# Bias products of the feed-forward issued beside the gate's feature products, in a delta-rule layer on one core

## The chip, the core and the metric

The kernel runs on one core of a Trainium2 chip. The metric is device time in microseconds (us) from launch to end. Five engines run their own instruction streams and meet only at semaphores: TensorE (PE in the rows; its weight loads are listed as PEld), VectorE (DVE), ScalarE (ACT), GpSimd (POOL) and SyncE (SP), which issues DMAs.

## What is computed

16 sequences of 1024 tokens, 256 wide, 4 heads of 64, all in fp32:

```python
xn = layernorm(x)
q, k, v = silu(causal_dwconv(xn @ Wq)), silu(causal_dwconv(xn @ Wk)), silu(causal_dwconv(xn @ Wv))
beta = sigmoid(xn @ Wb)
delta_out = delta_rule(l2norm(q), l2norm(k), v * beta, k * beta)     # chunks, a state carried along
local_long, local_short = dwconv(v, 64 taps), dwconv(v, 5 taps)
stats = head_stats(local_short, local_long, delta_out, v)            # mean, var, mean |.|, l2
p = floor_and_renorm(softmax((gelu([xn, stats] @ Wg1 + bg1) @ Wg2 + bg2) / softplus(temp)))
o = p0 * local_short + p1 * local_long + p2 * delta_out + p3 * v + static * sigmoid(xn @ Wres + bres) * local_short
og = sigmoid(gelu([xn, head_stats(o), head_stats(v)] @ Wog1 + bog1) @ Wog2 + bog2)
s = (rmsnorm(o * og) * norm_w) @ Wo
g = silu(xn @ W.T + b + (xn @ V_r) @ C.T)                            # the feed-forward
out = x + s * g
```

## The kernel before

Three phases run one after the other: `phase_project` (projections and convolutions of 4 taps), `phase_mix_time` (the long and short convolutions, and the inverses of the 32x32 blocks), and `phase_recur`, which alone is changed and takes the time from about 1120 us to the end.

`phase_recur` goes over the 128 tiles of 128 tokens in 64 pairs. A pair r passes through four stages in four steps that follow each other. In step r the pair r is A (the delta rule with its state), pair r-1 is B (statistics, gate, softmax), pair r-2 is C (weighted sum, feed-forward, output gate), pair r-3 is D (norm, output projection, `out = x + s * g`). Each engine has a function `iteration(A, B, C, D_)` in which the work of a step stands in an order written out by hand; a loop runs two steps per turn (even and odd pairs use other buffers, u = 0 and 1), with four steps ahead of it and five behind. An engine works its list strictly in order, so a wait holds all that stands behind it. SP's list of loads and stores is the same in both kernels.

What the prediction follows, by the names of the functions:

- Delta rule of A, for its tiles a = 0 and 1: `scores`, `merge_cross` and `merge_corner` (products of 32x32 that complete the inverse), `from_state` (needs the grown state), `solve` in two halves b, `predict` (between the halves), `attend`, `grow`. ScalarE copies between them (`take_gram`, `take_cross`, `take_corner`, `take_y`), VectorE makes `residual`, `mask` (the causal mask on the scores), `take_delta`, `grow_state`; on odd steps `grow_state` has one more operation, which clears the state at the end of a sequence.
- Gate of B: `hidden_xn` and `hidden_features` accumulate in one PSUM bank (`hid_ps`); the features are turned by `turn_features` and copied by `take_features`, then come `gate_hidden`, `logits`, `softmax_start`, `exponentials` on GpSimd, `softmax`, and `weigh_short`, `weigh_v`, `join_parts` on GpSimd. The square roots for the features are powers on GpSimd: `roots_of_inputs` and `roots_of_delta`.
- Feed-forward of C: `ffn(C, 0)` and `ffn(C, 1)` each multiply 128 tokens of xn by the weights into their half of the bank `out_ps`, and then add the bias by a product with a contraction of one row: `ones_row` and `b_row` lie at partition 32 of `x_rows` and `w_rows` (L2032 before). The features and their weights lie at partitions 0 to 15 of the same tensors (L2012 before). `ffn_ready` lets ScalarE take the tanh (`ffn_tanh`) and VectorE then make the gate (`ffn_gate`, L1634); after that the bank `out_ps` is used again by `turn_output(D)`, `take_oT`, `project(D)` and `fuse(D)` (L1665), and only then by the next `ffn`.
- Output gate: `output_xn`, `turn_output_features`, `output_features`, `output_logit`.

Each fp32 product shows as two records of PE.

## Time and profile before

| | |
|---|---|
| median of 3 runs | 2767.89 us (2763.1 to 2774.56) |
| profiled execution | 2778.78 us, its span 2777.1 us |
| busy over the span | PE 87%, PEld 65%, DVE 79%, ACT 54%, POOL 67% |
| chain that ended last | PE 50%, DVE 4%, issue 3%, ACT 2%, POOL 1% |
| 1119 to 1245 us | the first steps of the recurrence, granted clock 0.67 |
| 1245 to 2698 us | its full steps, granted clock 1.00 |
| 2698 to 2777 us | the last steps, granted clock 0.70 |

The profiled execution is 10.9 us (0.4%) above the median. A share over the whole span mixes three phases, so the recurrence is read from rows of its own stretch. A PE record of the timeline lasts longer than the distance to the next one, since products are pipelined; the cost of a product on TensorE is the distance from its start to the start of what follows.

### The profile page before, as it was taken

What the parts mean: (1) busy time and instruction counts of PE and PEld (TensorE: products, weight loads), DVE (VectorE), ACT (ScalarE), POOL (GpSimd) and SP (SyncE); (2) the same over time, 40 slices, a digit from 0 to 9 for tenths busy, and PEclk for the clock granted to TensorE, in tenths of its full rate; (3) what the DMA queues carried; (4) which work ended last, traced back from release to release, by engine and by line L of the source; (5) the groups of instructions that cost most, each with busy time, mean ns of one, the idle gap of its engine ahead of it and who ended that gap; (6) DMA issues with size and microseconds to landing.
All of it is one profiled execution on the core that took longest, in us unless ns stands there. A gap on an engine that the chain in (4) does not pass through costs nothing.

```text
span 2777.1 us, 73564 instructions
## 1 busy us (share of the span) xinstructions
PE 2426.0 (87%) x22820; PEld 1805.7 (65%) x22820; DVE 2197.3 (79%) x5766; ACT 1503.1 (54%) x3973; POOL 1863.4 (67%) x1494
## 2 busy tenths in 40 slices
PE   4989999995187755899999999999999999999996
PEld 2544544443177755677777777777777777777774
DVE  5899999995975997367777778777787777777774
ACT  3767777774044323345565555655556555565552
POOL 2565666655888870267777777777777777777775
PEclk9999999997589977589999999999999999999996
DMA  9555555555999976334444444444444444444431
GB/s 333 176 172 171 174 172 177 181 168 168 278 254 285 257 199 185 78 72 102 95 103 108 99 99 95 102 108 101 98 94 102 108 104 96 93 102 108 106 87 38
DMA packets 643090, 391.99 MB, mean 141 GB/s; under 512 B 425209, under 2 KB 591810, under 8 KB 636866
## 3 DMA queue, kind: packets, MB, share of 16 engines
q1 hardware_dynamic: 613458, 332.03, 45.5%
q10 hardware_dynamic: 22704, 34.75, 3.7%
q0 software_dynamic: 6848, 24.24, 3.0%
q8 instruction: 38, 0.62, 0.1%
q14 instruction: 42, 0.34, 0.0%
HBM read 239.14 MB, written 151.78 MB: 141 GB/s over the span
## 4 chain that ended last, share of the span: by engine, by line
PE 50%; DVE 4%; issue 3%; ACT 2%; POOL 1%; SPq 0%; DVEq 0%; DMA 0%; POOLq 0%; ACTq 0%
PE rec_bank L1954 6%; PE rec_bank L1895 5%; PE rec_bank L1987 5%; PE rec_bank L1997 4%; PE rec_bank L2030 4%; PE rec_bank L1936 3%; PE rec_bank L1966 3%; PE rec_bank L2032 3%; PE rec_bank L2079 2%; PE rec_bank L2021 2%; PE rec_bank L1941 2%; PE rec_bank L1976 2%; ACT resid L1761 2%; PE rec_bank L1925 1%; PE rec_bank L1912 1%
## 5 line engine op out<-in xcount | busy, mean ns | idle before, releaser
L399 DVE SCALAR_TENSOR_TENSOR acc<-pre,taps,acc 128x512 f32<-128x512 f32 x576 | 434.8, 817 | 5.4 <-ACT acc L494 5.2
L906 PE MATMUL mix_bank<-chan,toep 128*128 128x128 f32 x1024 | 223.7, 303 | 158.2 <-ACT short L857 65.2
L593 PE MATMUL bank<-xnT,w_qkv 128*128 128x512 f32 x768 | 350.5, 607 | 1.4 <-ACT xnT L484 1.4
L1375 POOL TENSOR_TENSOR roots<-ssq,half_exp 128x24 f32<-128x24 f32 x64 | 278.0, 4343 | 20.7 <-DVE ssq L1496 20.7
L906 PEld LDWEIGHTS mix_bank<-chan,toep 128*128 128x128 f32 x1024 | 169.0, 207 | 165.8 <-issue 118.4
L1761 ACT ACTIVATE resid<-rec_bank 64x256 f32<-64x256 f32 x256 | 97.0, 379 | 328.4 <-PE rec_bank L1954 323.1
L321 POOL TENSOR_TENSOR sq<-qkvT 128x2048 f32<-128x2048 f32 x32 | 126.8, 3961 | 204.4 <-ACT qkvT L505 204.4
L593 PEld LDWEIGHTS bank<-xnT,w_qkv 128*128 128x128 f32 x768 | 142.4, 192 | 160.1 <-issue 110.5
L1355 POOL TENSOR_TENSOR mixed<-short,w_short 128x512 f32<-128x512 f32 x64 | 66.8, 1044 | 241.3 <-DVE w_short L1617 241.3
L846 ACT ACTIVATE chan<-time_buf 128x512 f32<-128x512 f32 x64 | 70.6, 1106 | 273.6 <-PE mix_bank L907 128.2
L907 PE MATMUL mix_bank<-chan,toep 128*72 128x112 f32 x1024 | 193.9, 273 | 0.0
L1954 PEld LDWEIGHTS rec_bank<-resid,inv 64*64 64x64 f32 x2048 | 141.4, 137 | 80.3 <-issue 80.3
L314 POOL TENSOR_TENSOR token_tab<-small,small_exp 128x32 f32 (+1 forms) x32 | 183.5, 5733 | 5.0 <-DVE small L407 4.3
L1954 PE MATMUL rec_bank<-resid,inv 64*64 64x64 f32 x2048 | 176.1, 227 | 2.9 <-DVE resid L1464 0.9
L1343 POOL TENSOR_TENSOR prob<-e_base,logit 128x8 f32<-128x8 f32 x64 | 104.8, 1637 | 107.6 <-DVE logit L1594 107.6
L1741 ACT ACTIVATE gram<-rec_bank 128x192 f32<-128x192 f32 x256 | 70.6, 328 | 187.1 <-PE rec_bank L1895 187.1
L1496 DVE TENSOR_REDUCE ssq<-squares 128x8 f32<-128x512 f32 x256 | 168.2, 677 | 3.0
L493 ACT ACTIVATE pre<-bank 128x512 f32<-128x512 f32 x192 | 115.3, 600 | 95.7 <-PE bank L593 93.8
L789 DVE TENSOR_TENSOR prod_dve<-lower_dve,inv_dve 128x31 f32<-128x31 f32 (+15 forms) x279 | 156.1, 560 | 9.8 <-DVE inv_dve L793 0.2
L1895 PE MATMUL rec_bank<-qkT 64*128 64x256 f32 x1024 | 150.9, 415 | 2.6 <-DVE inv L1435 2.6
L793 DVE TENSOR_TENSOR inv_dve<-inv_dve,prod_dve 128x31 f32<-128x31 f32 (+15 forms) x279 | 142.7, 511 | 9.7 <-DVE prod_dve L789 0.2
L1987 PE MATMUL rec_bank<-resid,attn 128*128 128x64 f32 x1024 | 140.0, 281 | 10.3 <-ACT resid L1761 10.3
(218 smaller groups left out, 7052.6 us busy)
## 6 DMA issues: line engine op xcount, KB each, us to landing
toep<-pad_d SPq DMA_DIRECT2D x256, 200.0 KB, 6.2
qkT_d<-qkvT SPq DMA_DIRECT2D x32, 1024.0 KB, 4.1
qkT<-qkT_d SPq DMA_DIRECT2D x64, 512.0 KB, 3.8
pad_d<-pad SPq DMA_DIRECT2D x2, 8448.0 KB, 41.0
xin<-in_x POOLq DMA_DIRECT2D x32, 512.0 KB, 4.6
xnT_d<-xnT SPq DMA_DIRECT2D x32, 512.0 KB, 3.4
v_d<-v_tok SPq DMA_DIRECT2D x32, 512.0 KB, 2.7
k_d<-k_tok SPq DMA_DIRECT2D x32, 512.0 KB, 3.6
```

The costliest lines, as they stand in the source:

```text
L314: pool.tensor_tensor(token_tab[:, bass.ds(n * SUB, SUB), 0:2 * H], small[:, :, 0:2 * H], small_exp[:, :, :], ALU.pow).then_inc(pow_ready, 1)
L399: dve.scalar_tensor_tensor(acc[u][:, m, :], pre[u][:, m, j:j + ST], taps[:, m, j:j + 1], acc[u][:, m, :], ALU.mult, ALU.add).then_inc(tap_ ...
L593: ins = pe.matmul(proj_bank[m % 2][:, :], w_qkv[:, c, m * P:(m + 1) * P], xnT[u][:, c, :], start=(c == 0), stop=(c == CD - 1))
L789: eng.tensor_tensor(part, lower[:, j + 1:, j:j + 1].broadcast_to([P, below, width]), inv[:, j:j + 1, 0:width].broadcast_to([P, below, widt ...
L906: pe.matmul(sums, toep[t][:, c, kind, 0:P], chan[u][:, c, :], start=True, stop=True)
L907: ins = pe.matmul(sums[0:REACH, :].rearrange("p (b t) -> p b t", t=TPB)[:, :, 1:TPB], toep[t][:, c, kind, P:WT], before, start=False, stop ...
L1375: pool.tensor_tensor(roots[:, 0:3, :], ssq[:, 0:3, :], half_exp[:, 0:3, :], ALU.pow)\
L1496: dve.tensor_reduce(sum_sq, heads(squares[squares_at][:, :, :]), AX.X, ALU.add).then_inc(step, 1)
L1761: act.activation(y[rows, :], y_ps[rows, :], ACT.Copy).then_inc(y_sb, 1)
L1895: ins = pe.matmul(score_bank[e][:, c * 2 * P:(c + 1) * 2 * P].rearrange("p (g t) -> p g t", g=2), qkT[u][rows, 2 * c, a * P:(a + 1) * P], ...
L1954: ins = pe.matmul(y_ps[rows, h * DH:(h + 1) * DH], inv[u][rows, a, h, :], resid[rows, h * DH:(h + 1) * DH], start=False, stop=True, skip_g ...
L1987: ins = pe.matmul(o_ps[:, h * DH:(h + 1) * DH], attn[a][:, h, :], y[:, h * DH:(h + 1) * DH], start=False, stop=True, skip_group_check=True)
```

## The change

Both bias products leave `ffn`. They are issued in `hidden_features(B, C)`, each right behind the feature product of the same number m: features m = 0, bias m = 0, features m = 1, bias m = 1. `ffn_ready` is given by the second bias product. Since the bias of the first half now comes after the products of the second half, only the first product of the first half clears the bank. All five lists get a new order.

```diff
-            def hidden_features(r):
-                pe.wait_ge(featT_sb, r + 1)
+            def hidden_features(B, C):
+                if B:
+                    pe.wait_ge(featT_sb, B[0] + 1)
                 for m in range(CD):
-                    ins = pe.matmul(hid_ps[:, m, :], w_g1s[:, m * P:(m + 1) * P], featT[:, :],
-                                    start=False, stop=True, skip_group_check=True)
-                ins.then_inc(hidden_ready, 1)
+                    if B:
+                        feats = pe.matmul(hid_ps[:, m, :], w_g1s[:, m * P:(m + 1) * P], featT[:, :],
+                                          start=False, stop=True, skip_group_check=True)
+                    if C:
+                        bias = pe.matmul(out_ps[:, m, :], ones_row[:, :], b_row[:, :], start=False, stop=True,
+                                         skip_group_check=True)
+                if B:
+                    feats.then_inc(hidden_ready, 1)
+                if C:
+                    bias.then_inc(ffn_ready, 1)
...
                 for c in range(CD):
                     pe.matmul(out_ps[:, a, :], xnT[u][:, c, a * P:(a + 1) * P], w_ffn[:, c, :],
-                              start=(c == 0), stop=False)
-                ins = pe.matmul(out_ps[:, a, :], ones_row[:, :], b_row[:, :], start=False, stop=True)
-                if a == 1:
-                    ins.then_inc(ffn_ready, 1)
+                              start=(a == 0 and c == 0), stop=False, skip_group_check=True)
...
             def iteration(A, B, C, D_):
+                if D_:
+                    power_of_gate(D_)
                 if B:
+                    roots_of_inputs(B)
                     roots_of_delta(B)
```

The last piece is the head of GpSimd's list: `roots_of_inputs` stood near the end of the step of A and stands now at the head of the next one, where the same pair is B; `power_of_gate` likewise. On VectorE `delta_sums` and the squares' sum of V move from the head of a step to the end of the one before, and on ScalarE `square_delta` does. On TensorE `output_xn` moves from the end of B's step to the middle of C's.

TensorE, the head of an even step (names: `rec_bank` is PSUM, L2030 or L2037 the feed-forward, L2032 the bias, L1936/L1941 or L1934/L1939 `from_state`, L1997 or L1995 `hidden_xn`, L1895 or L1893 `scores`, L1954 or L1952 `solve`). Before:

```order
L2030 MATMUL rec_bank<-w_ffn,xnT_0 128x256 x2
L2032 MATMUL rec_bank<-w_rows,x_rows 128x256
L1130 ISA
L1936 MATMUL rec_bank<-state,qkT_0 128x128 x2
L1130 ISA
L1941 MATMUL rec_bank<-state,qkT_0 128x128 x2
L1994 ISA
L1130 ISA
L1997 MATMUL rec_bank<-xnT_1,w_g 128x256 x2
L1950 REGISTER_ALU
L1951 ISA
L1954 MATMUL rec_bank<-resid,inv_0 64x64 x4
```

The same place after:

```order
L1934 MATMUL rec_bank<-state,qkT_0 128x128 x2
L1130 ISA
L1939 MATMUL rec_bank<-state,qkT_0 128x128 x2
L1130 ISA
L2037 MATMUL rec_bank<-w_ffn,xnT_0 128x256 x2
L1992 ISA
L1130 ISA
L1995 MATMUL rec_bank<-xnT_1,w_g 128x256 x2
L1130 ISA
L1893 MATMUL rec_bank<-qkT_0 128x256 x4
L1949 ISA
L1952 MATMUL rec_bank<-resid,inv_0 64x64 x4
```

The bias product is gone, the state's products go ahead of the feed-forward, and the scores of the second tile stand ahead of the first solve.

TensorE, the middle of the step (L1912 or L1910 `merge_cross`, L2005 `turn_features`, L2012 or L2013 the features, L2016 the bias, L1925 or L1923 `merge_corner`). Before:

```order
L1912 MATMUL rec_bank<-direct,gram 32x32 x8
L2001 ISA
L2003 ISA
L2005 MATMUL rec_bank<-ident,feat 16x128 x2
L2030 MATMUL rec_bank<-w_ffn,xnT_0 128x256 x2
L2032 MATMUL rec_bank<-w_rows,x_rows 128x256
L2012 MATMUL rec_bank<-x_rows,w_rows 128x256 x2
L1920 REGISTER_ALU
L1925 MATMUL rec_bank<-inv_0,cross 32x32 x8
```

The same place after:

```order
L2037 MATMUL rec_bank<-w_ffn,xnT_0 128x256 x2
L1903 REGISTER_ALU
L1904 REGISTER_ALU
L1905 REGISTER_ALU
L1910 MATMUL rec_bank<-direct,gram 32x32 x8
L2013 MATMUL rec_bank<-x_rows,w_rows 128x256
L2016 MATMUL rec_bank<-w_rows,x_rows 128x256
L2013 MATMUL rec_bank<-x_rows,w_rows 128x256
L2016 MATMUL rec_bank<-w_rows,x_rows 128x256
L1918 REGISTER_ALU
L1923 MATMUL rec_bank<-inv_0,cross 32x32 x8
```

One bias product stood ahead of two feature products; now two of each alternate, and `merge_cross` has moved behind the feed-forward.

TensorE, the second half of the step, where the next pair's scores are made (L2047 `turn_output_features`, L1987 or L1985 `attend`, L1976 or L1974 `grow`, L2057 `output_features`). Before:

```order
L1895 MATMUL rec_bank<-qkT_1 128x256 x4
L1954 MATMUL rec_bank<-resid,inv_0 64x64 x4
L2044 ISA
L2045 ISA
L2047 MATMUL rec_bank<-ident,og_feat 8x128 x2
L1987 MATMUL rec_bank<-resid,attn_1 128x64 x4
L1905 REGISTER_ALU
L1906 REGISTER_ALU
L1907 REGISTER_ALU
L1912 MATMUL rec_bank<-direct,gram 32x32 x8
L1976 MATMUL rec_bank<-resid,k 128x128 x2
```

The same place after:

```order
L1893 MATMUL rec_bank<-qkT_1 128x256 x4
L1952 MATMUL rec_bank<-resid,inv_0 64x64 x4
L1903 REGISTER_ALU
L1904 REGISTER_ALU
L1905 REGISTER_ALU
L1910 MATMUL rec_bank<-direct,gram 32x32 x8
L2057 MATMUL rec_bank<-x_rows,w_rows 128x256
L1974 MATMUL rec_bank<-resid,k 128x128 x2
L1985 MATMUL rec_bank<-resid,attn_1 128x64 x4
```

`merge_cross` of the next pair now follows the last solve directly; `attend` comes three entries later.

## Rows read from the trace of the kernel before

**Rows 1.** Busy time by stretch: stretch, us, busy (x) of each engine, clock, DMA.
```profile
core 0: us, PE busy (x) PEld busy (x) DVE busy (x) ACT busy (x) POOL busy (x), PEclk, DMA share, GB/s
1245.00:2698.00 1453.00, 1402.02 (x13280) 1110.45 (x13279) 1148.35 (x3667) 838.92 (x2706) 1067.00 (x764) 1.00 0.43 100
```

**Rows 2.** Timeline of PE: first `from_state` of step 4, and of step 63.
```profile
1237.77 0.71 PE L1936 MATMUL rec_bank<-state,qkT 128*128 128x128 f32 x4
...
2698.15 0.71 PE L1936 MATMUL rec_bank<-state,qkT 128*128 128x128 f32 x4
```

**Rows 3.** Timeline of PE, an odd step: start, us, what, records, [idle before <-releaser].
```profile
2052.43 0.50 PE L2061 MATMUL rec_bank<-w_og,hidden 128*128 128x1 f32 x4
2052.79 1.11 PE L2030 MATMUL rec_bank<-w_ffn,xnT 128*128 128x256 f32 x4
2053.83 0.69 PE L2032 MATMUL rec_bank<-w_rows,x_rows 1*128 1x256 f32 x2
2054.45 0.71 PE L1936 MATMUL rec_bank<-state,qkT 128*128 128x128 f32 x4
...
2062.72 0.39 PE L2005 MATMUL rec_bank<-ident,feat 128*16 128x128 f32 x2
2062.94 1.03 PE L2030 MATMUL rec_bank<-w_ffn,xnT 128*128 128x256 f32 x4
2063.90 0.48 PE L2032 MATMUL rec_bank<-w_rows,x_rows 1*128 1x256 f32 x1
2063.90 0.48 PE L2012 MATMUL rec_bank<-x_rows,w_rows 16*128 16x256 f32 x1
...
2064.96 0.44 PE L1925 MATMUL rec_bank<-inv,cross 32*32 32x32 f32 x16
2065.33 0.71 PE L1936 MATMUL rec_bank<-state,qkT 128*128 128x128 f32 x4
...
2066.32 0.60 PE L2071 MATMUL rec_bank<-ident,mixed 128*128 128x128 f32 x4
...
2069.05 1.14 PE L1895 MATMUL rec_bank<-qkT 64*128 64x256 f32 x8
...
2070.72 0.38 PE L2047 MATMUL rec_bank<-ident,og_feat 128*8 128x128 f32 x2
2071.26 1.10 PE L1987 MATMUL rec_bank<-resid,attn 128*128 128x64 f32 x8 [0.16 <-ACT resid L1761]
...
2076.17 1.03 PE L2039 MATMUL rec_bank<-xnT,w_og 128*128 128x256 f32 x4
2077.03 0.50 PE L2061 MATMUL rec_bank<-w_og,hidden 128*128 128x1 f32 x4
2077.79 1.13 PE L2030 MATMUL rec_bank<-w_ffn,xnT 128*128 128x256 f32 x4 [0.25 <-DVE gate L1665]
...
2079.47 0.71 PE L1936 MATMUL rec_bank<-state,qkT 128*128 128x128 f32 x4
```

**Rows 4.** Timeline of ACT in the same step.
```profile
2064.71 0.60 ACT L1817 ACTIVATE gate<-rec_bank 128x512 f32<-128x512 f32 x1 [1.04 <-PE rec_bank L2032]
...
2070.23 0.55 ACT L1741 ACTIVATE gram<-rec_bank 128x192 f32<-128x192 f32 x2 [0.83 <-PE rec_bank L1895]
```

**Rows 5.** Timeline of DVE in the same step.
```profile
2065.34 0.69 DVE L1634 SCALAR_TENSOR_TENSOR gate<-gate,rec_bank 128x512 f32<-128x512 f32 x1 [0.48 <-ACT gate L1817]
...
2070.59 0.76 DVE L1444 TENSOR_TENSOR attn<-rec_bank,causal 128x256 f32<-128x256 f32 x2 [0.23 <-ACT gram L1741]
...
2072.87 0.15 DVE L1601 TENSOR_REDUCE red<-prob 128x2 f32<-128x8 f32 x1
```

**Rows 6.** Timeline of POOL in the same step.
```profile
2054.61 4.36 POOL L1375 TENSOR_TENSOR roots<-ssq,half_exp 128x24 f32<-128x24 f32 x1
...
2059.61 1.63 POOL L1327 TENSOR_TENSOR roots<-ssq,half_exp 128x8 f32<-128x8 f32 x1
...
2074.63 1.04 POOL L1355 TENSOR_TENSOR mixed<-short,w_short 128x512 f32<-128x512 f32 x1 [3.73 <-DVE w_short L1617]
...
2078.05 1.26 POOL L1348 TENSOR_TENSOR x<-x,gate 128x512 f32<-128x512 f32 x1
```

112 lines of the change are left out of this document (54 added, 58 removed).

## The prediction, made before the changed kernel was run

> **What bounds the kernel now.** I first read the busy shares by stretch and kept to the full steps of the recurrence, since nothing else is edited. There TensorE is busy 1402 of 1453 us (96%), VectorE 1148 (79%), GpSimd 1067 (73%) and ScalarE 839 [rows 1]. A busy TensorE need not be the bound, because product records overlap, so the second view is its timeline, read by distances between starts. There almost every entry begins where the last one's columns run out, and the few bracketed waits are short [rows 3]. So most of a step is TensorE's own work, and what leaves its list shortens the step, unless a wait grows. The steps are very even: from step 4 to step 63 TensorE goes from 1237.77 to 2698.15, which is 1460.38 / 59 = 24.75 us a step [rows 2]. The odd step shown lasts 2079.47 - 2054.45 = 25.02, so an even one lasts 24.49 [rows 3].
>
> **What the first bias product costs.** Its two records take 2054.45 - 2053.83 = 0.62 [rows 3]. It also cuts a run of full-size products. Four records of 256 columns with full-size products on both sides take 2077.03 - 2076.17 = 0.86; with a small tile behind them 2063.90 - 2062.94 = 0.96; after a break (no weights loaded ahead; I call this a cold start) and with a small tile behind them (2079.47 - 2077.79) - 0.62 = 1.06 [rows 3]. So leaving the full size costs 0.10 and coming back another 0.10. Both go with the bias: **-0.82 a step**.
>
> **What the second one costs.** It already starts together with the first feature product (both at 2063.90), and the whole block of six records takes 2064.96 - 2063.90 = 1.06, four places of two records at most [rows 3]. With two products of each in alternation it is eight records in the same four places, in different rows of the array and different banks. I take 1.06 again: **0**. If the added product did not find its place beside the features it would cost two more places, (0.86 / 4) x 2 = 0.43 [rows 3]; below zero it cannot go, as the features alone fill the four places.
>
> **Order, without waits.** `turn_features` has 16 columns and no cold start to pay (0.22 for two records, and the four that follow take 0.96 [rows 3]). It stood behind `merge_cross` and now stands amid full-size products, while `output_xn` comes cold behind a solve: **+0.10**. The other moves keep the number of changes of tile size.
>
> **Waits that go.** (1) `attend` of the second tile waits for ScalarE's copy of y right behind the last solve: `turn_output_features` to `attend` is 0.54, where a pair of such records takes 0.22, and the cold start adds 0.10: 0.42. In the new list `merge_cross`, `output_features` and `grow` stand between, so the copy is covered. (2) The feed-forward waits for `fuse` of D: on odd steps 0.76 passes ahead of it against 0.36 on even ones, and the cold start adds 0.10; on even ones the start is 0.08 slow (1.04 against 0.96) [rows 3]. The mean is 0.29. Now `merge_corner`, `output_logit` and both parts of `from_state` stand between `project` and `ffn`, more than 1.3 us, against one VectorE operation of 0.7, so it goes. (3) The rest of the odd step's surplus, 0.53 - 0.42 = 0.11, is a late first `residual`; with the feed-forward and `scores` ahead of the solve it is covered: 0.05. Together **-0.76**. The wait of `predict` between the half solves stands as before.
>
> **Waits that come.** (1) `merge_cross` of the next pair follows the last solve directly. It needs its scores copied and the first mask made. The mask begins 2070.59 - 2069.05 = 1.54 after the scores begin, one of the pair takes about 0.42 (half the 0.76 plus the overlap), and 0.1 passes to TensorE: 2.07 [rows 3, 5]. TensorE is there after scores and solve, 2070.72 - 2069.05 = 1.67 [rows 3]. Wait 0.40; before, `attend` stood between. (2) `turn_output` needs the gate made out of the same bank. `ffn_ready` now comes at the end of the block with the features, and `merge_cross` no longer stands after it. From the block's end: 0.07 for the last record, tanh 0.60, gate 0.69, and about 0.17 for three hand-overs, in all 1.53 [rows 4, 5]. TensorE has `merge_corner` 0.37 and `from_state` 0.99, 1.36 in all [rows 3]. Wait 0.17, with the cold start 0.26. Together **+0.66**. If neither showed it would be 0; if ScalarE or VectorE were held by something else at these two places, each could double, to 1.3.
>
> **Moves that I cost at nothing.** The state's products are first in the new step; `grow` of the second tile precedes them by `attend`, `project` (1.7 by the 0.86 above), `merge_corner` and `output_logit`, over 3 us, while VectorE needs some 1.3 for the state on odd steps. SP's list is the same; the load of xnT hangs on `ffn_ready`, a little later, with more than half a step to land. The roots of the inputs moved to the head of the next step, where GpSimd arrives no later than before. The tight cover is the ring over GpSimd: from `weigh_short` to the end of `add_x` 2079.31 - 2074.63 = 4.68, gate power and roots of inputs 5.00, roots of delta 1.63 [rows 6]; then about 0.5 on VectorE to the features; from `turn_features` to the next scores 2069.05 - 2062.72 = 6.33, plus `grow` 0.45, `merge_cross` 0.37, `turn_output_features` 0.3 and the wait 0.26, 7.7; scores to mask 1.54, masks 0.76, softmax 2074.63 - 2072.87 = 1.76 [rows 3, 5]. The ring is 23.6 against a new step of 24.75 - 0.82 = 23.93. It is covered by 0.3 only.
>
> **Sum.** -0.82 + 0 + 0.10 - 0.76 + 0.66 = -0.82 a step. 61 steps (3 to 63) have all four stages: 50 us. Steps 2, 64 and 65 also lose a first bias product, at a lower clock: 2 to 3 us. That is 52.5, so 2778.8 - 52.5 = 2726 for the profiled execution, and 2767.9 - 52.5 = **2715** for the median.
>
> **Rivals.**
> A, the new waits eat the gain. If both double and one more place waits, +1.5 stands against -1.48 and the time stays near 2768. For it: every copy on ScalarE now has fewer entries between it and its user. Against: the two engines have 21% and 42% of the time free [rows 1].
> B, TensorE is not the bound. By occupancy of what is not pipelined, weight loads fill 1110 of 1453 us (76%) and VectorE 1148 (79%) [rows 1]; if VectorE's chain set the step, its work is only moved and the time stays 2768. The Trainium skill (Perfetto Trace Analysis, Identifying the Most-Contended Engine) says to judge TensorE by the share of weight loads and not of matmuls, and to call the engine with the highest occupancy the bound; by it VectorE is first. Against: the starts on TensorE follow each other at column distance [rows 3].
> C, slower: the ring over GpSimd. `gate_features` stands ahead of the mask and `grow_state` in VectorE's list, so if the roots come late all that follows is late, and the delay returns with the next `weigh_short`. It decides from 0.3 us above my sum, and makes the kernel slower from 1.2 above it, some 11% on GpSimd's 11.3 us. At 1.5 above, a step is 25.1: +0.35 x 61 = 21, 2789.
> D, the new waits don't come: -1.48 x 61 = 90, 2675 to 2680.
> E, the change does not do what it says: the alternating products run one after the other. 0.43 x 61 = 26 is given back, 2741. Against: the two records that share a start [rows 3].
>
> **Chances.** Forecast (2700 to 2735) 0.68, D 0.10, E 0.05, A 0.08, B 0.03, C 0.06. A measurement of this kernel tells about 0.5% (14 us) from no change. Faster 0.84 (forecast, D, E, and a little of A), same 0.10, slower 0.06. The range for 8 in 10 takes the forecast, E, half of D and part of A: 2688 to 2758.
>
> **What would show it.** In the changed profile: no 1-row product behind the first feed-forward; feature and bias records starting in pairs, the block still 1.06; odd and even steps equally long, 23.9; `merge_cross` of the next pair waiting 0.4 for the mask; `turn_output` waiting up to 0.3 for the gate; no wait of `ffn` for `fuse` and none of the second `attend`; `turn_features` without a wait. I am wrong if `turn_features` waits for VectorE (C), if the block takes 1.5 (E), or if VectorE has no idle time ahead of the waits (B).

## The result, and the profile after

| | before | after |
|---|---|---|
| median of all runs | 2767.7 us (2763.1 to 2774.6) | 2840.4 us (2834.6 to 2843.9) |
| ratio | | 1.026 (1.0243 to 1.0277) |
| span of the profiled execution | 2777.1 us | 2839.2 us |
| `from_state` of step 4 to that of step 63 | 1460.4 us, 24.75 a step | 1536.2 us, 26.04 a step |

The forecast was 2715 us, and 2688 to 2758 as the range. The changed kernel is 2.6% slower than before: the size and the side are both missed.

The steps are no longer of steady length. By the starts of the first `from_state` their lengths repeat as 24.16, 25.84, 28.48, 24.17, 24.16, 30.16. So there is an undisturbed step of 24.16 and two kinds of disturbance: one adds 1.68 (25.84), the other 4.32 (28.48, and 30.16 on top of the first). First, busy time by stretch, to be read against [rows 1]; PEclk is the granted TensorE clock.

```profile
core 0: us, PE busy (x) PEld busy (x) DVE busy (x) ACT busy (x) POOL busy (x), PEclk, DMA share, GB/s
1245.00:2757.00 1512.00, 1422.95 (x13118) 1134.43 (x13117) 1133.58 (x3630) 828.72 (x2680) 1082.51 (x757) 0.94 0.40 96
1877.00:2074.00 197.00, 182.23 (x1780) 145.88 (x1779) 153.76 (x495) 109.73 (x354) 147.33 (x101) 1.00 0.43 101
2136.00:2146.00 10.00, 9.84 (x110) 8.10 (x108) 7.41 (x29) 7.00 (x22) 5.82 (x6) 1.00 0.79 175
2146.20:2156.20 10.00, 10.00 (x53) 7.82 (x52) 5.64 (x19) 6.34 (x21) 5.21 (x5) 0.50 0.00 0
```

Before, the clock was 1.00 over all full steps of the recurrence [rows 1]. Now it is 0.94, and this is made of stretches at 0.50, which is the level of 1.2 GHz instead of 2.4. From 2146.2 on, TensorE is busy all the time and issues 53 records where the ten microseconds ahead held 110. Between step 4 and step 63 there are 19 such stretches, 174 us in all, most of them 10.24 us long.

Next the timeline of TensorE without such a stretch, one odd step (35) and the head and middle of the even one behind it (36), beside [rows 2, 3].

```profile
1222.27 0.69 PE L1934 MATMUL rec_bank<-state,qkT 128*128 128x128 f32 x4
...
2027.38 0.69 PE L1934 MATMUL rec_bank<-state,qkT 128*128 128x128 f32 x4
...
2038.52 0.48 PE L2013 MATMUL rec_bank<-x_rows,w_rows 16*128 16x256 f32 x1
2038.53 0.48 PE L2016 MATMUL rec_bank<-w_rows,x_rows 1*128 1x256 f32 x1
...
2039.58 0.44 PE L1923 MATMUL rec_bank<-inv,cross 32*32 32x32 f32 x16
...
2041.26 0.63 PE L2075 MATMUL rec_bank<-ident,mixed 128*128 128x128 f32 x4 [0.15 <-DVE gate L1633]
...
2044.33 1.13 PE L1893 MATMUL rec_bank<-qkT 64*128 64x256 f32 x8
...
2046.45 0.44 PE L1910 MATMUL rec_bank<-direct,gram 32*32 32x32 f32 x16 [0.38 <-DVE attn L1443]
...
2047.99 1.00 PE L1985 MATMUL rec_bank<-resid,attn 128*128 128x64 f32 x8
2048.83 1.95 PE L2083 MATMUL rec_bank<-w_out,oT 128*128 128x256 f32 x8
...
2051.07 0.61 PE L2065 MATMUL rec_bank<-w_og,hidden 128*128 128x1 f32 x4
2051.54 0.69 PE L1934 MATMUL rec_bank<-state,qkT 128*128 128x128 f32 x4
...
2062.34 0.38 PE L2003 MATMUL rec_bank<-ident,feat 128*16 128x128 f32 x2 [1.50 <-DVE og_feat L1566]
...
2758.47 0.69 PE L1934 MATMUL rec_bank<-state,qkT 128*128 128x128 f32 x4
```

The pair of feature and bias products starts 0.01 us apart and the block is 2039.58 - 2038.52 = 1.06. The second `attend` and the feed-forward have no wait any more; `merge_cross` waits 0.38 for the mask and `turn_output` 0.15 for the gate. The odd step is 2051.54 - 2027.38 = 24.16. Then, in the even step, `turn_features` waits 1.50 for VectorE. The timeline of GpSimd in the same two steps shows who is late, beside [rows 6].

```profile
2027.52 1.28 POOL L1348 TENSOR_TENSOR x<-x,gate 128x512 f32<-128x512 f32 x1
2028.75 0.71 POOL L1371 TENSOR_TENSOR og<-inv_e,og 128x2 f32<-128x2 f32 x1
2029.42 4.17 POOL L1375 TENSOR_TENSOR roots<-ssq,half_exp 128x24 f32<-128x24 f32 x1
...
2049.30 1.04 POOL L1360 TENSOR_TENSOR v_mix<-v_mix,prob 128x512 f32<-128x512 f32 x1
...
2052.31 1.27 POOL L1348 TENSOR_TENSOR x<-x,gate 128x512 f32<-128x512 f32 x1 [0.62 <-DVE gate L1664]
...
2054.21 5.76 POOL L1375 TENSOR_TENSOR roots<-ssq,half_exp 128x24 f32<-128x24 f32 x1
```

And VectorE there, with its answers to [rows 5] (L1664 is `fuse`, L1476 the clearing of the state, near the end of odd steps only).

```profile
2026.65 0.69 DVE L1664 SCALAR_TENSOR_TENSOR gate<-rec_bank,gate 128x512 f32<-128x512 f32 x1
...
2033.62 0.20 DVE L1530 TENSOR_TENSOR sum<-sums 128x32 f32<-128x32 f32 x1
...
2040.43 0.69 DVE L1633 SCALAR_TENSOR_TENSOR gate<-gate,rec_bank 128x512 f32<-128x512 f32 x1 [0.60 <-ACT gate L1816]
...
2049.50 0.98 DVE L1476 TENSOR_SCALAR state<-state,keep 128x256 f32<-128x256 f32 x1
...
2051.45 0.68 DVE L1664 SCALAR_TENSOR_TENSOR gate<-rec_bank,gate 128x512 f32<-128x512 f32 x1
...
2057.78 0.19 DVE L1530 TENSOR_TENSOR sum<-sums 128x32 f32<-128x32 f32 x1
...
2059.25 0.17 DVE L1653 TENSOR_SCALAR rms<-rms 128x8 f32<-128x8 f32 x1
2061.67 0.19 DVE L1544 TENSOR_REDUCE feat_raw<-roots 128x8 f32<-128x32 f32 x1 [2.25 <-POOL roots L1327]
```

Ahead of the odd step `fuse` begins 0.73 before `from_state`; ahead of the even one only 0.09 before it, since the odd step ends with a clearing of 0.98. GpSimd's addition of x waits 0.62 for it, so the roots of the inputs start 2.67 into the step instead of 2.04. They then still run when VectorE comes to its chain of short operations (2057.78 to 2059.42), and take 5.76 instead of 4.17. In the odd step that chain begins at 2033.62, just behind the roots' end at 2033.59. 22 of the 64 take this long; before, none did.

So the 75.8 us more between step 4 and step 63 are, by these lengths: 59 undisturbed steps, 59 x (24.16 - 24.75) = -35; 22 late roots, 22 x 1.68 = +37; the stretches at half clock, 16 x 4.32 and three short ones of about 1.6, +74. Step 4 starts at 1222.27 instead of 1237.77, and this brings the 76 down to the 62 us between the spans.

Where the clock falls in the changed kernel, the timeline of TensorE ahead of the stretch at 2146 shows (L2075 `turn_output`, L1893 the next pair's `scores`):

```profile
2142.92 0.63 PE L2075 MATMUL rec_bank<-ident,mixed 128*128 128x128 f32 x4 [0.16 <-DVE gate L1633]
...
2145.98 2.01 PE L1893 MATMUL rec_bank<-qkT 64*128 64x256 f32 x8
```

All 16 long stretches begin so, in the next pair's scores and 3.2 to 3.4 us behind the wait ahead of `turn_output`. The long wait of `turn_features` lies 8 us ahead of 8 of them and is absent ahead of the other 8.

### The profile page after: what moved, and what is told of

Read it like the earlier page. It is cut to its first block, busy times and chain, and to the rows that moved or that the text cites. A ratio compares the mean times of both kernels' runs of the same rounds, so it can differ in the third digit from the quotient of the medians.

```text
span 2839.2 us, 73477 instructions
## 1 busy us (share of the span) xinstructions
PE 2445.9 (86%) x22820; PEld 1832.3 (65%) x22820; DVE 2197.6 (77%) x5766; ACT 1500.3 (53%) x3973; POOL 1884.7 (66%) x1494
## 3 DMA queue, kind: packets, MB, share of 16 engines
q0 software_dynamic: 6848, 24.24, 3.0%
## 4 chain that ended last, share of the span: by engine, by line
PE 41%; issue 6%; DVE 6%; POOL 5%; ACT 3%; SPq 0%; POOLq 0%; DMA 0%; DVEq 0%; ACTq 0%
PE rec_bank L1893 5%; PE rec_bank L1952 4%; PE rec_bank L2083 4%; PE rec_bank L2037 3%; PE rec_bank L1985 3%; PE rec_bank L1995 3%; PE rec_bank L1964 2%; PE rec_bank L1974 2%; PE rec_bank L2013 2%; PE rec_bank L2028 2%; POOL roots L1375 2%; PE rec_bank L1910 2%; PE rec_bank L2043 1%; DVE gate L1633 1%; PE rec_bank L2075 1%
## 5 line engine op out<-in xcount | busy, mean ns | idle before, releaser
L1375 POOL TENSOR_TENSOR roots<-ssq,half_exp 128x24 f32<-128x24 f32 x64 | 302.0, 4719 | 19.9 <-DVE ssq L1495 19.9
L1952 PEld LDWEIGHTS rec_bank<-resid,inv 64*64 64x64 f32 x2048 | 145.7, 141 | 82.3 <-issue 82.3
L1952 PE MATMUL rec_bank<-resid,inv 64*64 64x64 f32 x2048 | 181.8, 232 | 2.0 <-ACT inv L1752 1.0
L1463 DVE TENSOR_TENSOR resid<-vn,rec_bank 64x256 f32<-64x256 f32 x256 | 106.0, 414 | 83.8 <-PE rec_bank L1964 75.7
L1893 PE MATMUL rec_bank<-qkT 64*128 64x256 f32 x1024 | 161.9, 440 | 2.6 <-DVE inv L1434 2.6
L2083 PE MATMUL rec_bank<-w_out,oT 128*128 128x256 f32 x512 | 161.1, 471 | 0.7 <-ACT oT L1828 0.7
L793 DVE TENSOR_TENSOR inv_dve<-inv_dve,prod_dve 128x31 f32<-128x31 f32 (+15 forms) x279 | 153.5, 550 | 9.7 <-DVE prod_dve L789 0.2
L789 DVE TENSOR_TENSOR prod_dve<-lower_dve,inv_dve 128x31 f32<-128x31 f32 (+15 forms) x279 | 144.8, 519 | 9.8 <-DVE inv_dve L793 0.2
```

The lines of the kernel that those rows point to most:

```text
L789: eng.tensor_tensor(part, lower[:, j + 1:, j:j + 1].broadcast_to([P, below, width]), inv[:, j:j + 1, 0:width].broadcast_to([P, below, widt ...
L793: eng.tensor_tensor(inv[:, j + 1:, 0:width], inv[:, j + 1:, 0:width], part, ALU.subtract)\
L1375: pool.tensor_tensor(roots[:, 0:3, :], ssq[:, 0:3, :], half_exp[:, 0:3, :], ALU.pow)\
L1893: ins = pe.matmul(score_bank[e][:, c * 2 * P:(c + 1) * 2 * P].rearrange("p (g t) -> p g t", g=2), qkT[u][rows, 2 * c, a * P:(a + 1) * P], ...
L1952: ins = pe.matmul(y_ps[rows, h * DH:(h + 1) * DH], inv[u][rows, a, h, :], resid[rows, h * DH:(h + 1) * DH], start=False, stop=True, skip_g ...
L2083: ins = pe.matmul(out_ps[:, a, :], oT[:, c, a * P:(a + 1) * P], w_out[:, c, :], start=(c == 0), stop=(c == CD - 1))
```

## The experiments

All are set against runs of the kernel before on the same chip (2765 to 2769 us). "Half clock" is the number and the sum of the stretches at 0.50 between step 4 and step 63, "long roots" how many of the 64 took over 5.5 us; both from the profiled execution, as is the length of an undisturbed step (one value, or those of the two parities, even first). Of e17 the fastest of four executions stands there, which is the profiled one; the others took 3140 to 3150 us, with a granted clock of 0.83 over the span instead of 0.86. e6 and e15 leave out part of the computation, the clearing of the state, so their output is not that of the kernel.

| kernel | median, us | ratio (95%) | step, us | half clock | long roots |
|---|---|---|---|---|---|
| before | 2767.7 | 1 | 24.49/25.02 | none | 0 |
| after | 2840.4 | 1.026 (1.0243 to 1.0277) | 24.16 | 19, 174 us | 22 |
| e1 roots first | 2750.1 | 0.994 (0.9921 to 0.9965) | 24.16/24.25 | 10, 34 | 0 |
| e2 bias edit alone | 3028.5 | 1.093 (1.0900 to 1.0957) | 24.65/25.39 | 31, 635 | 0 |
| e3 order alone | 2908.9 | 1.049 (1.0451 to 1.0528) | 25.25 | 20, 239 | 15 |
| e4 fill turn_features | 2883.3 | 1.042 (1.0402 to 1.0436) | 25.55/25.75 | 20, 116 | 17 |
| e5 before, gate first | 2766.0 | 1.001 (0.9999 to 1.0024) | 24.49/25.01 | none | 0 |
| e6 clear one column | 2829.1 | 1.024 (1.0214 to 1.0260) | 24.16 | 17, 154 | 23 |
| e7 e1, fill merge_cross | 2881.4 | 1.042 (1.0371 to 1.0461) | 25.25 | 15, 157 | 0 |
| e8 e1, swap | 2753.8 | 0.996 (0.9947 to 0.9975) | 24.23 | 11, 38 | 0 |
| e9 before, one product | 2785.2 | 1.005 (1.0032 to 1.0063) | 24.76/25.28 | none | 0 |
| e10 bias edit, scores | 2879.4 | 1.040 (1.0380 to 1.0420) | 24.85/25.26 | 16, 198 | 0 |
| e11 e1, one product | 2778.0 | 1.003 (1.0021 to 1.0044) | 24.38/24.52 | 18, 61 | 0 |
| e12 e1, light work spread | **2738.1** | **0.990 (0.9880 to 0.9914)** | 24.05/24.25 | 8, 27 | 0 |
| e13 e1, project alone | 2762.2 | 0.998 (0.9968 to 0.9992) | 24.02/24.24 | 5, 79 | 0 |
| e14 before, gathered | 2910.8 | 1.052 (1.0491 to 1.0539) | 25.90 (odd) | 51, 184 | 0 |
| e15 no clearing | 2744.9 | 0.992 (0.9901 to 0.9946) | 24.16 | 9, 31 | 0 |
| e16 e13, merge_cross moved | 2805.3 | 1.016 (1.0136 to 1.0176) | 24.23/24.44 | 10, 123 | 0 |
| e17 before, two moves | 3036.5 | 1.098, one execution | 25.32/25.85 | 43, 488 | 0 |
| e18 e16, turn later | 2832.4 | 1.023 (1.0215 to 1.0253) | 25.50/25.54 | 8, 34 | 0 |

### The late roots: e1, e5, e6, e15

e1 is the changed kernel with GpSimd's roots ahead of the gate's power.

```diff
-                if D_:
-                    power_of_gate(D_)
                 if B:
                     roots_of_inputs(B)
+                if D_:
+                    power_of_gate(D_)
+                if B:
                     roots_of_delta(B)
```

> The new kernel with one exchange on GpSimd: the roots of the inputs first, the gate power behind them, so the roots start 0.67 us earlier in the step. Theory (the roots start late after a step that clears the state, then overlap VectorE's short operations, take 5.76 instead of 4.17 us, make turn_features wait 1.5 us, and after such a wait the granted clock falls): roots always 4.2 us, no wait ahead of turn_features, clock 1.00 over the full steps, every step 24.2 us, total 2720 to 2740. Rival (TensorE has simply too many short waits in the new order, and its clock falls without the long one): roots 4.2 us, but the clock still falls about every 78 us, total near 2800. Second rival (the long roots have nothing to do with what VectorE does at the time): 5.76 us stays in one step of three, total near 2840.

All 64 roots took 4.16 to 4.18, the wait of `turn_features` went, and the kernel gained 90 us on the changed one and is faster than before. The time is still 10 us above the bound expected, since the clock did fall, though for 34 us and not 174. So one swap on GpSimd took away the 1.68 and also most of the half clock.

e5 does the opposite move alone in the kernel before.

```diff
+                if C:
+                    power_of_gate(C)
                 if A:
                     roots_of_inputs(A)
-                if C:
-                    power_of_gate(C)
```

> The kernel before with only this edit: GpSimd computes the gate's power (0.67 us) ahead of the roots of the inputs instead of behind them, as the changed kernel does. Theory (the roots take 5.76 us instead of 4.35 when they start late enough to lie beside VectorE's short operations on 4-byte features; nothing else of the change is needed): they start 0.67 us later, at least a third of the 64 take over 5.5 us, VectorE waits for them, turn_features waits for VectorE by 0.3 to 1.0 us, and the step grows from 24.75 to 25.0 to 25.7: 2785 to 2825 us, a few us more if the granted clock falls. Rival (the length comes from other parts of the change, or 0.67 us isn't late enough to meet those operations): all 64 stay at 4.2 to 4.4 us and the time stays within 2760 to 2778 us.

Nothing: the rival held. 0.67 us later is not late enough in that kernel. e6 asks for the cause of the rest, the late `fuse`.

```diff
-                    dve.tensor_scalar(state[:, :, :], state[:, :, :], keep[:, bass.ds(n, 1)], None, ALU.mult)\
+                    dve.tensor_scalar(state[:, :, 0:1], state[:, :, 0:1], keep[:, bass.ds(n, 1)], None, ALU.mult)\
```

> The changed kernel, but VectorE's multiplication of the state by the keep factor touches one column instead of all; that part of the computation is left out. Theory (in half of the steps this operation takes 0.98 us beside GpSimd's work, fuse is 0.64 us late, GpSimd's addition of x waits for it, and the roots start late and take 5.76): fuse is early in every step, the addition doesn't wait, the roots take 4.2 in at least 60 of 64, turn_features waits nowhere and undisturbed steps are 24.1 to 24.3 without the 25.84: 2740 to 2765 us with short falls of the clock as in the kernel with the roots ahead. Rival (the roots are late by the order of GpSimd's list alone, the clearing only marks which steps): 15 or more of the 64 still take over 5.5 us and the time is 2825 to 2845 us.

2829 us and 23 long roots, as the rival said, but the edit had not done what it was for. VectorE and GpSimd in e6, from their timelines:

```profile
1836.10 0.86 DVE L1476 TENSOR_SCALAR state<-state,keep 128x2 f32<-128x2 f32 x1
1836.88 0.67 DVE L1495 TENSOR_REDUCE ssq<-squares 128x8 f32<-128x512 f32 x1
...
1835.90 1.04 POOL L1360 TENSOR_TENSOR v_mix<-v_mix,prob 128x512 f32<-128x512 f32 x1
1837.02 1.27 POOL L1366 TENSOR_TENSOR mixed<-mixed,v_mix 128x512 f32<-128x512 f32 x1
```

Two elements per partition took 0.86, and ended at 1836.96, 0.02 behind GpSimd's `v_mix` operation (1836.94). The duration is a wait for that one. The shortest of the 32 took 0.23. So e15 leaves the operation out altogether.

```diff
-                    dve.tensor_scalar(state[:, :, :], state[:, :, :], keep[:, bass.ds(n, 1)], None, ALU.mult)\
-                        .then_inc(state_step, 1)
+                    dve.sem_inc(state_step, 1)
```

> The changed kernel without VectorE's multiplication of the state by the keep factor (that part of the computation is left out; only its semaphore is given). With one column instead of all it still took 0.86 us and ended 0.03 us after GpSimd's v_mix operation beside it, so that the run with one column took nothing away. Theory (this operation waits for GpSimd's to end, delays fuse by 0.5 us in every second step, the addition of x waits for fuse, and the roots then start 0.6 us late and take 5.76 us): fuse is early in every step, GpSimd's addition doesn't wait in undisturbed steps, at least 50 of the 64 roots take 4.2, undisturbed steps are 24.1 to 24.3 with few of 25.8: 2740 to 2775 us with what falls of the clock remain. Rival (the roots are late for another reason): 20 or more of 64 take over 5.5 us, 2820 to 2845 us.

The theory held: 4.16 to 4.18 in all 64, 24.16 in both parities, 2744.9 us. So the clearing beside `v_mix` makes `fuse`, x and the roots late, and late roots are long: without the clearing (e15), or with the roots earlier in GpSimd's list (e1), none was. What on VectorE lengthens them is not shown.

### What part of the change does what: e2, e3

e2 is the kernel before with the bias edit (both hunks of the diff in `hidden_features` and `ffn`) and the old order; e3 is the new order with `hidden_features` and `ffn` of before.

> The kernel before with the move of the bias products alone, in the old order of all five lists. Theory (the edit itself is worth the bias block and its two changes of tile size, 0.82 us a step, part of which comes back as waits for VectorE, which does not get faster): steps of 24.0 to 24.4 us, total 2725 to 2748, clock 1.00. Rival (the alternation of the products or the later ffn_ready is what costs): steps above 25 us, total above 2790.

> The new order of all five lists, but each feed-forward half with its bias product as before. Theory (the new order is short of TensorE work between its other engines' chains only because the bias block left): steps 24.16 + 0.8 = about 25.0 us, roots 4.2 us since VectorE's short operations come 0.8 us later in the step, clock 1.00, total about 2780. Rival (the order alone makes the long roots and the lower clock): roots of 5.8 us in some steps, clock falls, total 2840 or more.

In undisturbed steps the bias edit costs 0.27 in the old order (24.65 and 25.39, mean 25.02, against 24.75) and gives 25.25 - 24.16 = 1.09 in the new one; the new order alone costs 0.50. Steps of 24.62, the figure in an expectation further down, are odd ones right behind a step with a fall, in which the other engines had caught up. Why the old order can't use the edit, the timelines of e2 show (L1997 `hidden_xn`, L1954 `solve`, L1966 `predict`; on VectorE L1464 `residual`):

```profile
1369.18 1.03 PE L1997 MATMUL rec_bank<-xnT,w_g 128*128 128x256 f32 x4
1371.10 0.65 PE L1954 MATMUL rec_bank<-resid,inv 64*64 64x64 f32 x8 [0.89 <-issue]
1372.30 0.65 PE L1966 MATMUL rec_bank<-resid,gram 64*64 64x64 f32 x8 [0.56 <-ACT resid L1761]
1372.88 1.32 PE L1895 MATMUL rec_bank<-qkT 64*128 64x256 f32 x8
...
1370.59 0.40 DVE L1464 TENSOR_TENSOR resid<-vn,rec_bank 64x256 f32<-64x256 f32 x1
```

The saved time is a wait of 0.89 ahead of `solve`, which needs the `residual` that ends at 1370.99 on a VectorE busy without a break since 1366.36; on even steps it is 0.57. The clock falls behind it, at 1373.7, for 27.3 us. Either half of the change makes the clock fall. e3's 13 long falls (13.7 or 17.1 us) begin behind the block `ffn` with its bias, `merge_cross`, features, `merge_corner`, and no wait lies in the 8.8 us ahead of any of them. That block comes back below.

### Is it the new waits, or the length of the step: e4, e7, e8, e9, e10, e11

e4 puts six products that nothing reads ahead of `turn_features`'s wait, e7 six of them into e1 ahead of the wait of `merge_cross(nxt, 0)`. The piece of e7:

```diff
+                    for _ in range(6):
+                        pe.matmul(hid_ps[:, 0, 0:P], ident[:, :], w_ffn[:, 0, 0:P], start=True, stop=True)
```

> The new kernel with six more products of 128 columns on TensorE ahead of the wait of turn_features, 1.3 us of work whose result nothing reads. Theory (the lower clock comes from TensorE standing idle at that wait, and costs 4.3 us each time): the clock stays at 1.00, steps of 25.5 to 25.9 us, total about 2805 to 2815, faster than the new kernel in spite of the added work. Rival (the clock falls for another reason): 1.3 us more in each step without the wait, total 2880 to 2900.

> The changed kernel with the roots ahead of the gate's power (2750 us; ten stretches of 3.4 us at half clock, each some 3 us after merge_cross of the next pair had waited 0.38 us), and in addition six products of 128 columns that nothing reads, issued ahead of that wait. They take 0.32 us of the 0.38. Theory (this new wait, in a stretch of short products, is what lets the clock fall): the granted clock is 1.00 from step 4 to step 63, all steps 24.1 to 24.3, 2730 to 2740 us. Rival (the clock falls by what the whole stretch of the step is made of, or by the other waits): as many falls as without the products or about as many, 2745 to 2755 us, and a little more if the products delay merge_cross.

In e4 the wait of `turn_features` is gone, and 20 stretches of 116 us in all remain, with 17 long roots, and 2883 us: its rival. So the clock falls without that wait too. In e7 one such product takes 0.21 and not 0.05, so six overfill a wait of 0.38, and the step grew by 1.0. What counts here is the clock: with the wait of `merge_cross` gone, it was low for 157 us instead of 34, which neither theory nor rival had. The falls now began at or just ahead of the next pair's scores, 2.8 to 3.4 us behind the wait ahead of `turn_output`. A filled wait did not protect the clock. e8 puts `output_features` into that wait instead.

> The changed kernel with the roots ahead of the gate's power, and on TensorE output_features (0.62 us) ahead of merge_cross of the next pair, so that it lies in that one's wait of 0.38 us. Theory (the wait is a plain loss on TensorE's path and nothing else is near): the wait is gone, undisturbed steps are 23.75 to 23.85, and the clock doesn't fall in steps 4 to 63 if it was this wait that let it: 2710 to 2725 us; with the falls as they were 2722 to 2732. Rival 1 (output_features waits for ScalarE's copy instead, or another engine's ring of 24.1 us is next): steps stay at 24.0 to 24.2, 2735 to 2755 us. Rival 2 (a denser order makes GpSimd's ring late, as the bound of 23.6 says from steps below 23.6 only): turn_features waits for VectorE and the steps alternate.

It then waits itself (0.44, for ScalarE's copy), the step stays at 24.23 and the falls at 11: rival 1. e9 and e11 add one product of 64 columns to the kernel before and to e1, and so change nothing but the length of the step.

> The kernel before with one product of 64 columns more in each step, which nothing reads, right ahead of turn_features; nothing else is moved. Its own time is about 0.11 us (a product of 128 columns of this kind took 0.21 in the run with six of them). Theory A (the clock falls where a place of the step meets one of the instants at which it can change, and the steps of before, of 24.75 us, meet them nearly always at the same few places, so a change of length alone brings other places there): steps of 24.85, and falls to half clock appear in the rows between step 4 and 63, several of them, each 1.7 to 4.3 us: 2785 to 2840 us. Theory B (the falls come from the new order or the new waits, and before's order has no place that lets the clock fall): no fall, 2770 to 2778 us.

> The changed kernel with the roots ahead of the gate's power (2750 us, steps of 24.16 to 24.25, ten stretches of 3.4 us at half clock), and one product of 64 columns more in each step right ahead of turn_features, which nothing reads (about 0.11 us). Theory A (length of the step decides which of its places meet the instants at which the clock can change): the undisturbed step is 24.27 to 24.36 and the number of falls changes clearly, to under 4 or over 15: under 2745 or over 2765 us. Theory B (each fall comes from the wait of merge_cross, whatever the length): 8 to 12 falls again, 2755 to 2760 us (61 times 0.11 more).

The kernel before kept its full clock with 0.27 us more a step (0.11 was expected, hence 2785 us); e1 went from 10 stretches to 18 with 0.25 more. So the length of the step changes how often a kernel falls that can fall, and this one added length did not make the order of before fall. e10 is e2 with the scores of the second tile ahead of the first solve and `hidden_xn(B, 1)` ahead of the second (and ScalarE's copies to match), which fills e2's wait with real work.

> The kernel before with the bias edit and, of the whole new order, only this: TensorE issues the scores of the second tile ahead of the first solve and hidden_xn(B, 1) ahead of the second, and ScalarE copies y ahead of gram. Against the bias edit alone (undisturbed steps 24.62, 635 us at half clock) the two places where TensorE waited 0.89 and 0.56 us ahead of solve and predict get work. Theory (the bias edit's gain was lost in these waits, and they let the clock fall): undisturbed steps 23.8 to 24.1, few falls, under 60 us at half clock in all: 2715 to 2760 us. Rival 1 (the falls come with the shorter step and the bias edit, whatever fills the waits): undisturbed steps as short, but over 150 us at half clock and over 2800 us. Rival 2 (the gain needs the rest of the order: merge_cross or turn_features wait as long): undisturbed steps 24.4 to 24.8, 2770 us and up.

The half clock went from 635 to 198 us, undisturbed steps stayed as long as in e2 (24.85/25.26, mean 25.06), and the time is 2879: between rival 1 and rival 2. It doesn't settle the cause.

### What stands beside what: e14, e13, e12, e16, e17, e18

Ahead of the falls in after, e1, e7, e8, e10 and e11 TensorE issues many products that use few rows or small tiles of the array (16 rows, 8, 1, 32 by 32, 64 by 64; called light below). e14 takes the kernel before and moves two light groups together.

```diff
+                if C:
+                    output_features(C[0])
+                if nxt:
+                    merge_corner(nxt, 0)
                 if A:
                     grow(A, 1)
                 if D_:
                     project(D_[0], 0)
-                if nxt:
-                    merge_corner(nxt, 0)
-                if C:
-                    output_features(C[0])
```

> The kernel before with no bias edit and GpSimd's, VectorE's and ScalarE's orders as they were: TensorE alone issues output_features and merge_corner of the next pair (products on 8 rows and on 32 by 32) ahead of grow(A, 1) and project(D, 0) instead of behind them, so that they follow merge_cross of the next pair directly. Theory L: the clock, which never fell in before between step 4 and 63, falls to half in several steps (at least 5 stretches), the undisturbed step stays at 24.7 to 25.1: 2780 to 2850 us. Rival M (before's kernel has no bias pairs and none of the new waits, so it can't fall): no stretch at half clock, 2760 to 2790 us by what merge_corner waits for its copy.

51 falls, in a kernel with nothing of the change in it. But `output_features` also waits 1.08 there, just ahead of them. e17 has no such wait: the kernel before, `merge_cross(A, 1)` behind `ffn(C, 1)`, and `turn_output_features` ahead of the next scores.

```diff
                     attend(A, 0)
-                    merge_cross(A, 1)
                 if B:
                     turn_features(B[0])
                 if C:
                     ffn(C, 1)
+                if A:
+                    merge_cross(A, 1)
...
+                if C:
+                    turn_output_features(C[0], C[2])
                 if nxt:
                     scores(nxt, 0)
                 if A:
                     solve(A, 1, 1)
-                if C:
-                    turn_output_features(C[0], C[2])
```

> The kernel before, with no bias edit, and with two of the new order's moves on TensorE alone: merge_cross(A, 1) behind ffn(C, 1) instead of ahead of turn_features, and turn_output_features ahead of the next pair's scores instead of behind the last solve. No dummy product and no new wait stands ahead of the scores; attend of the second tile, behind them, waits about 0.5 us for ScalarE's copy of y, since turn_output_features no longer parts it from the solve. Theory L (the gathering of light products is enough; no new wait is needed at the place): the clock falls in several steps (3 or more stretches between step 4 and 63, most of them 10 us or longer), each beginning within about 1 us of the start of the next pair's scores; undisturbed steps 24.9 to 25.4, 2795 to 2860 us. Rival W (the falls need idle time just ahead, as the 0.16 us ahead of turn_output or the 0.38 ahead of merge_cross): no fall at that place, none or only short ones behind attend's wait, 2770 to 2800 us.

The slowest of all: 3037 us, 9.8% above before, and more in its three other executions. Steps are undisturbed up to 1640, then the clock falls again and again. Busy time by stretch in e17, the last three around one fall:

```profile
1300.00:1640.00 340.00, 323.91 (x3009) 254.72 (x3008) 262.92 (x831) 193.56 (x620) 240.07 (x173) 1.00 0.41 95
1720.00:1734.50 14.50, 13.87 (x122) 10.70 (x121) 12.01 (x35) 6.14 (x21) 13.42 (x10) 1.00 0.59 124
1726.10:1734.80 8.70, 8.70 (x89) 6.87 (x90) 6.16 (x23) 4.52 (x14) 7.70 (x7) 1.00 0.85 168
1735.00:1755.00 20.00, 19.53 (x107) 15.10 (x107) 9.32 (x31) 9.40 (x31) 6.53 (x7) 0.50 0.10 31
```

And its timeline of TensorE ahead of that fall (it begins at 1734.8):

```profile
1726.06 0.65 PE L1966 MATMUL rec_bank<-resid,gram 64*64 64x64 f32 x8 [0.56 <-ACT resid L1761]
1726.63 1.13 PE L1895 MATMUL rec_bank<-qkT 64*128 64x256 f32 x8
...
1731.73 0.69 PE L2032 MATMUL rec_bank<-w_rows,x_rows 1*128 1x256 f32 x2
1732.36 0.44 PE L1912 MATMUL rec_bank<-direct,gram 32*32 32x32 f32 x16
1732.73 1.12 PE L2012 MATMUL rec_bank<-x_rows,w_rows 16*128 16x256 f32 x4
1733.78 0.44 PE L1925 MATMUL rec_bank<-inv,cross 32*32 32x32 f32 x16
1734.15 0.71 PE L1936 MATMUL rec_bank<-state,qkT 128*128 128x128 f32 x4
```

No row from 1726.63 to the fall has a wait in brackets, TensorE is busy in all of the 8.70 us ahead of it, and 1731.73 to 1734.15 is light work without a break. The same holds for all 43 falls: none has a wait in the 8 us ahead. That a wait just ahead is needed is refuted. That the lightness of the products is what does it is argued from where the falls begin, and not shown. The place was not the one expected (the next scores), but the end of this block. The move of `merge_cross(A, 1)` behind `ffn` is one that the change makes too, and e3's long falls begin behind the same block; the changed kernel's own begin later, in the next scores.

The other direction is to spread the light groups in e1. e13 only puts `project(D, 0)` ahead of `merge_cross(nxt, 0)`; e12 also the first three of these pieces, and lets SyncE's load of xnT wait for `output_xn`:

```diff
-                    output_xn(C[0], C[2])
+                    ffn(C, 1)
                 if A:
                     attend(A, 0)
...
-                if C:
-                    ffn(C, 1)
-                if A:
                     merge_cross(A, 1)
...
                     from_state(A, 1)
+                if C:
+                    output_xn(C[0], C[2])
                 if D_:
                     turn_output(D_[0], D_[2])
...
+                if D_:
+                    project(D_[0], 0)
                 if nxt:
                     merge_cross(nxt, 0)
```

> The same without the first two moves: only project(D, 0) stands ahead of merge_cross of the next pair. Theory L: the longest stretch of light products is broken, but the other one (merge_cross(A, 1), the 1.06 us of feature and bias products, merge_corner) still lies within a few us of turn_output_features, scores and solve; fewer falls than the ten stretches of the kernel it is made from (0 to 6), steps 23.8 to 24.1: 2715 to 2738 us. Rival M: ten stretches or more as before, 2725 to 2750 us.

> The changed kernel with the roots ahead of the gate's power, and three pieces of TensorE's order put elsewhere so that products that fill the array (128 rows by 128 columns) stand between those that use a small part of it: project(D, 0) ahead of merge_cross of the next pair (in its wait of 0.38 us), ffn(C, 1) where output_xn stood, merge_cross(A, 1) ahead of and output_xn behind the 1.06 us of feature and bias products, ahead of turn_output (in its wait of 0.17 us). SyncE's load of xnT waits for output_xn too. Theory L (the clock falls where products on small parts of the array follow each other for long, counted together with the waits; the new order gathers them, before's spreads them): no fall to half clock between step 4 and 63, undisturbed steps 23.8 to 24.1, 2705 to 2730 us. Rival M (the falls come from the bias edit, whose pairs use 16 rows and 1 row for 1.06 us, or from a wait as such): steps of 23.8 to 24.1 with falls, over 10 stretches, 2735 to 2790 us. Rival N (the moves cost waits, for y ahead of attend or for VectorE's features): no fall, steps of 24.3 and up, over 2745 us.

e12 is the fastest kernel of the study, 1.0% below before and 3.6% below the changed one, by a shorter step (both new waits are gone; `merge_corner` waits 0.30 and `turn_features` on even steps 0.13 in their place) and 27 us of half clock against 34 in e1. "No fall" was not reached. In e13 the short falls went and five long ones came, so its gain of 0.07 us a step was lost. e16 (shown) and e18 tried to do better; e18 is e16 with `turn_output_features` behind the last solve and `output_features` behind `attend`.

```diff
                     grow(A, 0)
+                    merge_cross(A, 1)
                 if C:
                     ffn(C, 1)
-                if A:
-                    merge_cross(A, 1)
```

> The kernel with project(D, 0) ahead of merge_cross of the next pair (2762 us, steps 24.02/24.24, five falls of 16 us each), and one more move: merge_cross(A, 1) ahead of ffn(C, 1) instead of behind it, so that 0.96 us of full-size products part it from the 1.06 us of feature and bias products; output_xn stays where it was, so merge_corner doesn't wait 0.3 us for ScalarE's copy as in the kernel with all three moves (2738 us, eight falls of 3.4 us, each beside that wait). Theory L: undisturbed steps 24.0 to 24.25, at most 30 us at half clock between step 4 and 63 and short falls only: 2720 to 2742 us. Rival M (the falls don't hang on which products stand between the light ones): as many and as long as with project alone, 2750 to 2765 us.

> The kernel with project(D, 0) ahead of merge_cross of the next pair and merge_cross(A, 1) ahead of ffn(C, 1) (2805 us; ten falls, 123 us, all beginning about 3 us behind the wait of turn_output, at the scores), and turn_output_features moved back to where it stood before the change, behind the scores and the last solve; output_features then stands behind attend, so that it doesn't wait for its features. Theory L (0.3 us less of light products ahead of the scores): fewer and shorter falls at that place, at most 50 us at half clock, undisturbed steps 24.0 to 24.6 (output_logit may wait up to 0.5 us for its hidden layer), 2720 to 2765 us. Rival W (the wait of 0.17 us ahead of turn_output lets the clock fall, and it is still there): 8 or more falls, 100 us or more, over 2790 us.

e16 missed: ten falls of 123 us in all, each beginning at or just ahead of the next pair's scores. e18 moved `turn_output_features` (0.3 us of light work) out of the stretch ahead of them, left the wait of 0.17 ahead of `turn_output`, and the half clock went to 34 us, as expected; but `from_state` now waited 0.8 for VectorE, the step is 1.2 longer, and the time is 2832. Since the length of the step alone changes the number of falls (e11), e18 does not show which of the two did it.

## Why the prediction was wrong

**Held.** The block of pairs (1.06), with no price for the second bias; the waits of `attend` and `fuse` that went; the waits of `merge_cross` (0.38 against 0.40) and `turn_output` (0.15 against 0.17) that came; equal undisturbed steps. Undisturbed, the step is 24.16 against the 23.93 of the sum: the gain is 0.59, not 0.82. Most of the 0.23 between them lies in three small terms: from `merge_corner` to `turn_output` 2041.26 - 2039.58 = 1.68 passes instead of 1.36 [rows 3], so this wait costs 0.32 against 0.26; from the scores to `merge_cross` it is 2046.45 - 2044.33 = 2.12 against 2.07; and `output_logit` takes 0.47 ahead of `from_state`, where 0.36 passed on even steps before [rows 3].

**Failed, the ring over GpSimd.** "It is covered by 0.3 only" was right as a warning, but I priced the ring with durations from a kernel in which it was not tight, the roots with the gate's power at 5.00. Rival C was the mechanism that came, at the place I named (`turn_features` waits for VectorE). Its price was mis-sized: C took a steady 0.35 a step and 2789 us, where 1.68 came in 22 steps. Two things were not in the sum: the clearing of the state waits for GpSimd's operation and delays `fuse` by 0.6 at the end of odd steps, and roots that then start 0.6 later take 1.6 longer. In the odd step the roots end 0.03 us ahead of VectorE's chain, so 0.6 was enough. C also had a chance of only 0.06, though the text itself says that 0.3 covers it.

**The other rivals.** E did not come: the pairs share their starts. B not in the changed kernel: with the new order undisturbed steps got 1.09 shorter with the work that left TensorE, so the share of weight loads and VectorE did not name the bound there. In the old order its mechanism is real: in e2 the same work leaves, `solve` waits for a busy VectorE, and the steps get 0.27 longer. So the order is what made room for the edit, which the prediction did not say. Of A and D nothing showed.

**Failed, the missing term.** The granted clock is in [rows 1] as 1.00, and I took it as given. It is the larger loss: 74 us of the profiled execution. Each rival was about who waits for whom, and e17 shows that the clock can fall where TensorE has not waited for 8 us. The part on "Order, without waits" priced the moves at 0.10, by tile sizes; what an order does to the clock was not in it, and two moves alone were worth 488 us at half clock in e17.

**How the two hang together.** With roots and clock together the loss is 111 us against a gain of 35. Slower had a chance of 0.06, all of it for C, and nothing stood for the clock. e1 and e15 show that the two losses are coupled: without the late roots the half clock shrank from 174 to about 30 us, and the time fell to 0.6% (e1) and 0.8% (e15, which leaves the clearing out) below before. By which way late roots bring long falls is open: the clock falls without the wait of `turn_features` too (e4), and in other orders without a late root (157 us in e7, 123 in e16).

**Open.** What exactly lets the clock fall. An order that puts light work in a row is enough, without a wait (e17). Spreading it did not reliably help: against 34 us in e1, e12 had 27, but e13 79 and e16 123. The step's length changes the count (e11). In e2 and e14 idle time stood with the light work, and no run separates the two there. Why before's order stays clear of it, and by how much, is not measured.

## What to carry to other kernels

When an order is changed on a TensorE that is always busy, compare not only waits but what now stands side by side, and read the granted clock of every variant: two moves that gathered products on few rows or small tiles made the kernel before 9.8% slower in its fastest execution, most of it by the clock. Full-size products between them are worth a try (e12), but no rule. Where a ring over a slow engine is covered by a few tenths, put its longest operation first in that engine's list: one swap (e1) was worth 90 us. And take the duration of an operation from a neighbour that works at the same time, not from a quieter place.
